# Gate and up weights of the last four experts as fp16 halves in an 8-core transformer kernel

## The edit

Gate and up of experts 12 to 15 become three fp16 matmuls a product, as in experts 2 to 4; their down product stays fp32. Their fp16 halves are made on the chip, in eight pieces of 128x512: the high half on ScalarE in the slots 7 to 12, the low half on VectorE in the slots 8 to 13. The halves are written over the weights of experts 1 to 4, which are done by then. The eleven chunks are placed anew: high halves in the slots 6 to 16, low halves in 6, 7 and 13 to 15, the last four in slot 17. The score broadcasts go in seven groups, not six. The low halves of keys and values move from GpSimd to slot 3 of VectorE. After `aggregate` TensorE gets ten matmuls without a use, 112 columns each, behind a wait; the mean that `aggregate` on VectorE reads from PSUM is copied to SBUF first.

```diff
+LATE_SPLITS = (12, 13, 14, 15)
+LATE_HOMES = (1, 2, 3, 4)
+PIECES_AT = {7: (0,), 8: (1,), 9: (2, 3), 10: (4,), 11: (5, 6), 12: (7,)}
+CHUNK_LOWS_AT = {6: (0,), 7: (1, 2), 13: (3,), 14: (4, 5), 15: (6,), 17: (7, 8, 9, 10)}
+PIECE_LOWS_AT = {8: (0,), 9: (1, 2), 10: (3,), 11: (4, 5), 12: (6,), 13: (7,)}
+ROW_LOWS_AT = 12
-GROUPS = [range(0, FIRST_SPLIT)] + [range(i, min(NE, i + GROUP)) for i in range(FIRST_SPLIT, NE, GROUP)]
+GROUPS = [range(0, 2), range(2, 5), range(5, 8), range(8, 10), range(10, 12), range(12, 13), range(13, 16)]
-FIRST_CHUNK = 7
+CHUNKS_AT = {6: (0, 1), 7: (2,), 10: (3,), 12: (4,), 13: (5, 6), 14: (7, 8), 15: (9,), 16: (10,)}
-ROWS_AT = 9
+ROWS_AT = 11
...
-            "scores.1 last_project turn.0 turn.1 aggregate turn.2 first.0 turn.3 values.0 turn.4 turn.5 second.0 turn.6 first.1 "
+            "scores.1 last_project turn.0 turn.1 aggregate fill.10 turn.2 first.0 turn.3 values.0 turn.4 turn.5 second.0 turn.6 first.1 "
...
+        def late_half(e, part_):
+            home, c = LATE_HOMES[LATE_SPLITS.index(e)], part_ * KT * 2 * D
+            return slots[:, home, :].bitcast(F16)[:, c:c + KT * 2 * D]
...
+                elif tail_split(e):
+                    pe.wait_ge(w_lo, NSPLIT + 2 * (LATE_SPLITS.index(e) + 1))
...
-                        if split(e):
+                        if split(e) or tail_split(e):
                             parts = [(kt, wp, xp) for kt in range(KT) for wp, xp in ((0, 0), (0, 1), (1, 0))]
...
+            def fill(n):
+                pe.wait_ge(c_var, 2)
+                for _ in range(n):
+                    pe.matmul(bank[6][:, FREE_AT:512], ones16[:, :], ones16[:, 0:512 - FREE_AT], start=True, stop=True)
...
+            def high_piece(i):
+                e, c = piece_of(i)
+                act.wait_ge(in_w[e], 16)
+                act.wait_ge(acc_mm, LATE_HOMES[LATE_SPLITS.index(e)] + 1)
+                act.activation(late_half(e, 0)[:, c], slots[:, e, c], ACT.Copy, scale=WS).then_inc(w_scaled, 1)
...
-                if e == 4:
-                    pool.wait_ge(kv_ready, 1)
-                    pool.tensor_tensor(k16[:, 1], kT[:, :, :], k16[:, 0], ALU.subtract).then_inc(k_lo, 1)
-                if e == 5:
-                    pool.wait_ge(vhi_ready, 1)
-                    pool.tensor_tensor(by_head(1), val64[:, :, :].rearrange("p k (h v) -> p k h v", h=NH), by_head(0), ALU.subtract).then_inc(vlo_ready, 1)
...
+            def low_piece(i):
+                e, c = piece_of(i)
+                dve.wait_ge(w_scaled, NSPLIT + i + 1)
+                dve.scalar_tensor_tensor(late_half(e, 1)[:, c], slots[:, e, c], WS, late_half(e, 0)[:, c],
+                                         ALU.mult, ALU.subtract).then_inc(w_lo, 1)
...
                 if e == 3:
+                    dve.wait_ge(kv_ready, 1)
+                    dve.tensor_tensor(k16[:, 1], kT[:, :, :], k16[:, 0], ALU.subtract).then_inc(k_lo, 1)
+                    dve.wait_ge(vhi_ready, 1)
+                    dve.tensor_tensor(by_head(1), val64[:, :, :].rearrange("p k (h v) -> p k h v", h=NH), by_head(0), ALU.subtract).then_inc(vlo_ready, 1)
...
                 mean = bank[6][:, MEAN_AT:MEAN_AT + 1]
+                dve.tensor_copy(x3mean[:, :], mean)
```

More of the change, by code:

```diff
@@ L58 @@
 NREP = 8
-MEAN_AT, SQUARE_AT = 300, 352
+MEAN_AT, SQUARE_AT, FREE_AT = 300, 352, 400
 RAW_COL = 384
@@ L180, in chip_program @@
         rl, rm, om, oc = sb("rl", [P, NH]), sb("rm", [P, KT, NH]), sb("om", [P, KT, NH]), sb("oc", [P, KT])
+        x3mean = sb("x3mean", [P, 1])
         id64, logps = sb("id64", [P, P]), sb("logps", [P, 1])
@@ L281, in split, with tail_split, piece_of @@
             return FIRST_SPLIT <= e < FIRST_SPLIT + NSPLIT
+        def tail_split(e):
+            return e in LATE_SPLITS
+        def late_half(e, part_):
+            home, c = LATE_HOMES[LATE_SPLITS.index(e)], part_ * KT * 2 * D
+            return slots[:, home, :].bitcast(F16)[:, c:c + KT * 2 * D]
+        def piece_of(i):
+            return LATE_SPLITS[i // 2], slice((i % 2) * CHUNK, (i % 2 + 1) * CHUNK)
         def split_stage(i):
@@ L291, in w16 @@
         def w16(e, part_, which, kt, m):
+            if tail_split(e):
+                c = kt * 2 * D + which * D + m * P
+                return late_half(e, part_)[:, c:c + P]
             c = part_ * WE + (KT * 2 * D + kt * D + m * P if which == 2 else kt * 2 * D + which * D + m * P)
@@ L889, in _ @@
                    "values": values, "x3_start": x3_start, "x3T_start": x3T_start, "own_turn": own_turn, "own_x3T": own_x3T, "own_x3": own_x3, "gates": gates,
-                   "warm": lambda n: keep_warm(n, bank[7])}
+                   "fill": fill}
             for name, args in run_order["pe"]:
@@ L959, in gates @@
                 for m in range(KT):
-                    act.activation(g[e % RING][:, m, :], bank[e % 2][:, m * TC:(m + 1) * TC] if e else g[0][:, m, :], ACT.Relu, scale=-1 / WS if split(e) else -1.0,
+                    act.activation(g[e % RING][:, m, :], bank[e % 2][:, m * TC:(m + 1) * TC] if e else g[0][:, m, :], ACT.Relu, scale=-1 / WS if split(e) or tail_split(e) else -1.0,
                                    bias=gb[:, e, m:m + 1]).then_inc(g_done, 1)
@@ L990, in scores_spread @@
                 act.activation(scB[:, first:first + n, :], pairs(bank[7 - i % 2][:, 0:n * TC], n), ACT.Copy,
-                               scale=(1 / WS if split(first) else WS) / SS).then_inc(scB_ready, 1)
+                               scale=(1 / WS if split(first) else 1 if tail_split(first) else WS) / SS).then_inc(scB_ready, 1)
             def chunk(i):
@@ L1027, in _ @@
                     act.activation(rows16[:, 0, :], rows[:, :], ACT.Copy, scale=WS).then_inc(cw_ready, 1)
-                for i in range(NCHUNK):
-                    if FIRST_CHUNK + i * (NE - 1 - FIRST_CHUNK) // NCHUNK == e:
-                        chunk(i)
+                for i in CHUNKS_AT.get(e, ()):
+                    chunk(i)
+                for i in PIECES_AT.get(e, ()):
+                    high_piece(i)
             act.activation(warm[:, :], one[:, :], ACT.Exp)
@@ L1156, in _ @@
             link("pool", pool, pool.tensor_scalar(ub1[:, :, :], gub[:, :, 2:4], 1.0, None, ALU.add))
+            late_experts = slice(LATE_SPLITS[0], LATE_SPLITS[-1] + 1)
+            pool.tensor_scalar(ub1[:, late_experts, :], gub[:, late_experts, 2:4], 1.0, WS, ALU.add, ALU.mult)
             pool.tensor_scalar(ub1[:, early_experts, :], gub[:, early_experts, 2:4], 1.0, WS, ALU.add, ALU.mult).then_inc(const_ready, 1)
@@ L1278, in ups @@
             def ups(e):
-                scale = WS if split(e) else 1.0
+                scale = WS if split(e) or tail_split(e) else 1.0
                 dve.wait_ge(up_mm, e + 1)
@@ L1346, in _ @@
                     centre(CENTRE_AT.index(e))
-                if e == ROWS_AT + 1:
+                if e == ROW_LOWS_AT:
                     dve.wait_ge(cw_ready, 3)
@@ L1353, in _ @@
                         keys_of((e - KEYS_AT - 2) // 2, par)
-                for i in range(NCHUNK):
-                    if FIRST_CHUNK + i * (NE - 1 - FIRST_CHUNK) // NCHUNK == e:
-                        chunk(i)
+                for i in CHUNK_LOWS_AT.get(e, ()):
+                    chunk(i)
+                for i in PIECE_LOWS_AT.get(e, ()):
+                    low_piece(i)
             raw_column = bank[7][:, RAW_COL:RAW_COL + KT * 2 * REP].rearrange("p (m r) -> p m r", m=KT)[:, :, 0]
@@ L1461, in last_x3, with project @@
                 split_thought(1, "in_gamma")
-            def project(n, col, ms, at):
+            def project(n, col, ms, at, mean=bank[6][:, MEAN_AT:MEAN_AT + 1]):
                 dve.wait_ge(col_mm, col)
@@ L1467, in project @@
                 dve.wait_ge(y_read, n)
-                link("dve", dve, dve.scalar_tensor_tensor(y[:, 0:ms], gsum[:, at:at + ms], bank[6][:, MEAN_AT:MEAN_AT + 1], y[:, 0:ms], ALU.mult, ALU.add))
+                link("dve", dve, dve.scalar_tensor_tensor(y[:, 0:ms], gsum[:, at:at + ms], mean, y[:, 0:ms], ALU.mult, ALU.add))
             def norm_constants():
@@ L1566, in _ @@
                    "last_lows": last_lows, "last_norm": last_norm, "last_column": last_column, "last_x3": last_x3, "x3_variance": x3_variance,
-                   "aggregate": lambda: project(1, 1, KT, HT), "norm_constants": norm_constants, "thought": thought, "variance": first_variance,
+                   "aggregate": lambda: project(1, 1, KT, HT, x3mean[:, :]), "norm_constants": norm_constants, "thought": thought, "variance": first_variance,
                    "first": lambda k: project(k + 2, 2 * k + 2, HT, 0), "activations": activations, "gelu_low": gelu_low, "second": second,
```

## What the kernel has to compute

```python
x = x + _L0_xattn_ref(ctx_512, _layernorm(x, axis=-1), ...)      # top-k adjacency
x = x + _L0_ffn_ref(_layernorm(x, axis=-1), ...)                 # 16 experts, all computed
x = x + _L1_xattn_ref(_layernorm(x, axis=-1), ctx_512, ...)      # 16 heads of 16
x = x + _L1_ffn_ref(_layernorm(x, axis=-1), ...)                 # 4 steps on the last token
...
    # _L0_ffn_ref
    gate_up = jnp.einsum('th,ehd->etd', x, gate_up_proj) + gate_up_proj_bias[:, None, :]
    gate = jnp.minimum(gate_up[..., ::2], LIMIT)
    up = jnp.clip(gate_up[..., 1::2], -LIMIT, LIMIT)
    glu = gate * jax.nn.sigmoid(gate * ALPHA)
    out = jnp.einsum('etd,edh->eth', (up + 1.0) * glu, down_proj) + down_proj_bias[:, None, :]
    out = (out * router_scores.T[:, :, None]).sum(axis=0)
    # the thought loop of _L1_ffn_ref
    thought = x_norm[:, -1, :] @ agg_w + agg_b
    for _ in range(K_STEPS):
        t = layer_norm(thought, pn_gamma, pn_beta)
        t = jax.nn.gelu(t @ d1_w + d1_b, approximate=False)
        thought = thought + (t @ d2_w + d2_b)
```

## The kernel as it stood

| | |
|---|---|
| time, median of 3 runs | 113.65 us (112.04 to 113.71) |
| profiled execution, its own time | 111.74 us |
| its span, slowest core (core 3) | 109.7 us (eight cores: 108.0 to 109.7) |
| mean granted clock by core | 0.964 to 0.997 |
| TensorE busy | 98.3 us, 90% |
| VectorE busy | 82.6 us, 75% |
| ScalarE busy | 65.6 us, 60% |
| GpSimd busy | 27.8 us, 25% |
| VectorE busy in 36 to 68 us, the expert slots | 28.85 us of 32 |
| ScalarE busy in the same stretch | 23.3 us of 32 |
| chain that ended last: TensorE, VectorE, ScalarE | 67%, 17%, 6% |
| GpSimd: low half of the keys, of the values | 1.38 us, 1.38 us |

### One profiled run, no edit

One profiled execution on the slowest core, in us unless ns is written; L12 is line 12 of the kernel. 1 busy time (PEld: TensorE's weight loads), 2 busy tenths in 40 slices (PEclk: granted clock), 3 DMA queues, 4 the chain that ended last, 5 costly groups with the idle time before them and its releaser, 6 DMA issues.

```text
span 109.7 us, 3026 instructions; the slowest of 8 cores (108.0 to 109.7 us)
## 1 busy us (share of the span) xinstructions
PE 98.3 (90%) x1154; PEld 84.9 (77%) x1154; DVE 82.6 (75%) x302; ACT 65.6 (60%) x156; POOL 27.8 (25%) x50
## 2 busy tenths in 40 slices
PE   5799999969999999999999999999694999999900
PEld 2467853859888999999999999887262999989800
DVE  0169999736883999889997978178989959996581
ACT  4227559674699966688867667122799983213310
POOL 4015398985300068500000000021001101101410
PEclk9999999999999999999999999999999589999999
DMA  3899999999999999997555300000000000000001
GB/s 82 158 292 319 293 340 327 312 347 354 360 303 324 337 364 338 331 352 243 119 178 136 144 0 0 0 6 0 0 0 6 0 3 6 6 0 6 0 0 48
DMA packets 4991, 17.65 MB, mean 161 GB/s; under 512 B 689, under 2 KB 1074, under 8 KB 4978
## 3 DMA queue, kind: packets, MB, share of 16 engines
q1 hardware_dynamic: 4978, 17.47, 49.9%
HBM read 17.33 MB, written 0.13 MB: 159 GB/s over the span
## 4 chain that ended last, share of the span: by engine, by line
PE 67%; DVE 17%; ACT 6%; issue 6%; POOL 2%; POOLq 1%; DVEq 0%
PE bank L536 19%; PE bank L554 11%; PE bank L391 5%; DVE scB L1222 4%; DVE mx L1515 3%; DVE top L1218 3%; PE bank L762 3%; PE bank L862 3%; PE bank L855 3%; PE bank L470 2%; PE bank L533 2%; PE bank L551 2%; ACT slots L1054 2%; PE bank L746 2%; PE bank L780 1%
## 5 line engine op out<-in xcount | busy, mean ns | idle before, releaser
L536 PE MATMUL bank<-xn,slots 128*128 128x129 f32 x192 | 23.6, 276 | 0.3 <-DVE xn L1240 0.3
L536 PEld LDWEIGHTS bank<-xn,slots 128*128 128x128 f32 x192 | 22.4, 191 | 0.4 <-issue 0.4
L554 PE MATMUL bank<-h,slots 128*128 128x129 f32 x88 | 11.5, 276 | 0.0
L960 ACT ACTIVATE g<-bank,gb 128x129 f32<-128x129 f32 x24 | 7.5, 363 | 6.5 <-PE bank L536 6.5
L554 PEld LDWEIGHTS bank<-h,slots 128*128 128x128 f32 x88 | 10.5, 191 | 0.2 <-DVE h L1305 0.2
L1125 POOL TENSOR_TENSOR slots<-slots 128x1536 f16<-128x1536 f32 x3 | 9.3, 3099 | 0.7 <-ACT slots L912 0.7
L1185 POOL TENSOR_TENSOR crstd<-cvar,mhalf 128x1 f32<-128x1 f32 x5 | 2.7, 547 | 23.2 <-DVE cvar L1395 14.2
L1054 ACT ACTIVATE slots<-bank,nb,osc 128x256 f32<-128x256 f32 x16 | 7.7, 566 | 1.3 <-DVE nb L1521 1.3
L1310 DVE SCALAR_TENSOR_TENSOR chain<-stage,chain 128x512 f16<-128x512 f32 x10 | 6.7, 686 | 2.2 <-ACT chain L1000 2.2
L1297 DVE SCALAR_TENSOR_TENSOR u<-u,scB 128x258 f32<-128x258 f32 x13 | 7.4, 567 | 1.3 <-ACT scB L990 1.3
L391 PE MATMUL bank<-ones 128*128 128x512 f16 x14 | 6.3, 612 | 1.4 <-POOL mhalf L1105 1.2
(11 more groups left out here) (336 smaller groups left out, 234.8 us busy)
## 6 DMA issues: line engine op xcount, KB each, us to landing
slots<-in_experts SPq DMA_DIRECT2D x16, 768.0 KB, 18.8
stage<-in_chain SPq DMA_DIRECT2D x10, 256.0 KB, 4.1
cw<-in_cw SPq DMA_DIRECT2D x1, 512.0 KB
pack<-in_pack SPq DMA_DIRECT2D x1, 477.0 KB, 7.1
late<-in_late SPq DMA_DIRECT2D x1, 384.0 KB, 24.6
bcw<-in_bcw SPq DMA_DIRECT2D x1, 256.0 KB, 3.5
ctx<-in_ctx SPq DMA_DIRECT2D x1, 192.5 KB, 2.5
xT<-in_xT SPq DMA_DIRECT2D x1, 129.0 KB, 2.4
```

The source lines that it names most:

```text
L536: mm = pe.matmul(o, w32(e, which, kt, m), x[:, kt, :], start=(kt == 0), stop=(kt == KT - 1))
L554: mm = pe.matmul(o, w32(e, 2, kt, m), h[e % RING][:, kt, :], start=False, stop=(last and m == kt == KT - 1))
L960: act.activation(g[e % RING][:, m, :], bank[e % 2][:, m * TC:(m + 1) * TC] if e else g[0][:, m, :], ACT.Relu, scale=-1 / WS if split(e) el ...
```

## Forecast, written ahead of the run

The prediction took TensorE's own work to be the chain from 37 to 71 us. Its terms, -1.7 + 0.4 - 0.6 = -1.9 us, led from 113.65 to 111.7 us, range 109.8 to 113.6.

## On the chip

New time over old: 1.0091, so slower.

| | before | after |
|---|---|---|
| time, median of 20 runs each | 113.66 us (111.19 to 113.85) | 112.81 us (112.38 to 114.92) |
| ratio after / before | | 1.0091, 95% interval 1.0058 to 1.0124 |
| profiled execution, its own time | 111.74 us | 114.92 us |
| spans of the cores | 108.0 to 109.7 us | 109.1 to 110.8 us, one core 112.8 us |
| attention input normalised to last column read, median of cores | 43.11 us | 44.52 us |

The change made the kernel 0.9% slower. The runs of the kernel before fall into two groups (7 at 111.2 to 112.6 us, 13 at 113.6 to 113.9 us), and the ratio compares the undisturbed ones of either kernel, so it stands above 1 although the median of all runs fell.

The account below looks back on a forecast made before the run.

Parts of the forecast that it names:

- Four experts at 1.37 instead of 1.79 us for gate and up: TensorE's chain, 37 to 71 us: four experts change from fp32 to split form, saving 1.7 us if their halves are ready.
- VectorE is 1.3 us over the idle time it had: VectorE in the expert slots: 5.5 us of new low pieces exceed its room by 1.3 us; charged 0.4 us after easing.
- The halves and chunks are ready when they are wanted: Late experts' slots: condition of the 1.7 us gain, worded "if their halves are ready"; no charge for chunk transfers.
- The low halves of keys and values fit into slot 3: VectorE in slot 3: these low halves, about 0.7 us each, fit into 1.30 us of idle time.
- Ten fill matmuls keep the clock and give 0.6 us: TensorE's idle stretch before the clock falls around 86 to 88 us: filling it was counted as 0.6 us gained.
- The way to the other side: Slots 8 to 15: overfilled VectorE delays TensorE, slot 17's low halves add 2.5 us; 115 us. Slower by over 2%: 0.07.
- The starting point: Whole kernel before the change: 113.65 us, from which the forecast subtracted 1.9 us.

## Looking back

### Why the prediction was wrong

The prediction was 1.9 us faster, from 113.65 to 111.7 us; measured, the kernel became 0.9% slower. **The main cause: ScalarE, in the slot of expert 14, waits 1.3 and 2.0 us for two transfers of later weights, because the change postponed the low half of chunk 3, which frees the staging buffer of chunk 7, from slot 9 to slot 13, and that of chunk 4, which frees chunk 8's, from slot 9 to slot 14. Everything of expert 15 on ScalarE stands behind that wait.** When only those transfers got places that were free earlier, the stretch from the norm to the read of the last column fell from 44.52 to 42.43 us and the ratio to the kernel before from 1.0091 to 0.9935. So even with these transfers in time the change gives 0.65%, not the 1.7% of the forecast.

- *Four experts at 1.37 instead of 1.79 us for gate and up: -1.7 us.* Right, a little too large. From the start of expert 5's gate and up to the end of expert 15's TensorE took 28.47 us before (37.77 to 66.24) and 27.03 us after (37.58 to 64.61): -1.4 us. Most of the rest is that the three fp32 down products between the late experts took 0.94 us each, not 0.89 us.
- *VectorE is 1.3 us over the idle time it had, eased by the two GpSimd products that no longer run beside it: 0.4 us.* Too small. With the transfers in time and the four last low halves left out, the column was read 4.89 us after the last gate and up (64.33 to 69.22 us), against 4.67 us before (66.24 to 70.91 us): 0.2 us, which lies within the five down products (4.69 against 4.47 us), and how much of it is VectorE's is open. The four low halves ahead of the column add 0.54 us (42.43 to 41.89 us from the norm to the column). Together 0.8 us. The easing itself was right and larger than the excess: two products of VectorE, beside GpSimd's, took 1.39 and 1.38 us before and 0.42 us each after, so 1.9 us came back.
- *The halves and chunks are ready when they are wanted.* This step failed. The prediction made it the condition of its gain ("if their halves are ready"), weighed the new placement only by engine time, and charged nothing for the transfers of the chunks; their starts hang on the low halves, through four staging buffers. In the kernel before the six late transfers were issued between 48.4 and 58.5 us, after between 47.3 and 67.4 us, and the last four land 2.7 us or more after their issue. The halves of the late experts were in time; chunks 7 and 8 were not, and gate 15 stands behind them. It cost 44.52 - 42.43 = 2.1 us. The sum for this stretch, -1.4 + 0.8 + 2.1 = +1.4 us (1.41 us unrounded), is what the two traces differ by (43.11 to 44.52 us).
- *The low halves of keys and values fit into slot 3.* Right: 0.68 and 0.69 us in an idle stretch of 1.30 us, and the first h starts 8.5 us after the norm in both kernels.
- *Ten fill matmuls keep the clock and give 0.6 us.* The size came close, in part by luck, and the cause was not shown. The rest behind the last column became 0.5 us shorter (38.69 to 38.17 us) and the granted clock fell on one core, not five. What a fall costs was judged about rightly: for the same piece of the serial loop, the one behind the fill, the five cores with a fall took 5.6 to 5.9 us before, the three at full clock 5.2 us. But with the fill taken out the clock stayed full on six of eight cores, which took 5.10 us for that piece, against 5.31 us with the fill: on a core that would not have fallen the fill costs 0.2 us. The time did not change measurably (1.0065 against 1.0091). In the kernel with early transfers, which has the fill, three cores fell to half clock at 76 to 82 us and their rest took 39.1 us, not 38.2 us. Why the fall moved or went is not settled. Another 0.2 to 0.3 us of the gain is an overlap that the prediction did not name: before, the four mask matmuls (0.86 us) stood between the last down product and TensorE's first use of the column, 0.66 us after its read; after, they ran while VectorE was late anyway, and the first use came 0.21 us after the read.
- *The way to the other side.* The prediction named a late column and low halves in slot 17 as the danger, by an overfilled VectorE. The place was right, the engine was not: the trace shows no wait of TensorE in the late slots before the one for the last h, and of the 2.8 us lost behind the last gate and up (7.5 against 4.7 us) the low halves' share was 0.5 us.
- *The starting point.* The sum began at 113.65 us, the median of three runs; the comparison stands on times of the kernel before near 112 us.

The Trainium skill, "PSUM — Partial Sum Buffer", section on engine and sequencer instructions, calls ScalarE's queue a strict FIFO. The trace agrees: gate 15 was done in PSUM at 64.6 us and read at 68.1 us, behind two copies (chunks 7 and 8, weights of d2, the serial loop's second product) that TensorE first uses at 89.9 us.

### What to carry to other kernels

When a copy out of a ring of staging buffers is moved, move the question with it: what transfer does this copy release, how long does it take to land, and who stands in order behind its reader? A consumer on an in-order engine that waits for data costs that engine all that follows, however short its own work. And barriers in a row hide each other. Leaving out the four low halves alone brought the last column 1.2 us forward, but ScalarE, held by the last late transfer and then by a table load of 1.28 us, took 0.9 us of it back, and the ratio only moved from 1.0091 to 1.0071. With the transfers in time the same low halves were worth 0.5 us.

### What was not expected of the hardware

A product of VectorE of 128x258 elements that takes 0.42 us alone took 1.39 us while GpSimd ran a 128x512 product of 1.38 us; moving two such products from GpSimd to VectorE, where they take 0.7 us each, cost VectorE 1.4 us and gave it 1.9 us back. A wait that ends in a swish on ScalarE was shown as "issue" on VectorE (2.02 us before the last h), so a long "issue" is to be checked against the other engines' timelines. The granted clock fell in different places in kernels that differ only in where four transfers land and when they start: nowhere from 64 to 104 us on seven of eight cores of the changed kernel, at 76 to 82 us on three cores with the early transfers, each of those three falls costing its core about 0.9 us.
